# New order tables for the block loop of a graph network's middle part on one core

**Profile.** The page is one execution under the profiler, slowest core; times in us unless marked ns, Lnnn a source line. Parts: engine busy times, 40 slices in busy tenths (PEclk is TensorE's granted clock), DMA queues, the critical chain, the costliest instruction groups (busy, mean ns, idle before and its releaser), DMA issues.

```text
span 1105.3 us, 20437 instructions
## 1 busy us (share of the span) xinstructions
PE 1060.1 (96%) x6748; PEld 979.0 (89%) x6748; DVE 775.9 (70%) x1536; ACT 606.2 (55%) x1056; POOL 662.6 (60%) x845
## 2 busy tenths in 40 slices
PE   7999999899999999999999999999999989999797
PEld 7899897699988999889998899987899879999795
DVE  7899857856657566675666656765787877789735
ACT  7999675545431454214552135514588846898440
POOL 3232447755487555775657756579855796447781
PEclk9999999999999999999999999999999999999999
DMA  5200011422012220122101210232112301132101
GB/s 130 31 1 1 7 39 55 145 67 87 1 51 86 60 86 1 49 86 60 59 29 49 86 49 17 95 118 76 48 26 63 101 1 49 25 101 81 39 1 47
DMA packets 56706, 60.84 MB, mean 55 GB/s; under 512 B 30056, under 2 KB 30556, under 8 KB 56479
## 3 DMA queue, kind: packets, MB, share of 16 engines
q1 hardware_dynamic: 56344, 59.31, 17.6%
q10 hardware_dynamic: 260, 0.21, 0.1%
HBM read 51.44 MB, written 4.12 MB: 50 GB/s over the span
## 4 chain that ended last, share of the span: by engine, by line
PE 75%; ACT 7%; DVE 6%; POOL 5%; issue 3%; DMA 2%; DVEq 0%; POOLq 0%; SPq 0%; PEldq 0%; ACTq 0%
PE ps L408 41%; PE ps L1873 8%; PE ps L430 7%; PE ps L852 5%; PE ps L2270 3%; PE ps L2526 3%; PE ps L2198 2%; POOL w_lo L448 2%; ACT away L803 1%; PE ps L1328 1%; PE ps L1315 1%; PE ps L1847 1%; DMA w_raw<-L_gnn_wk 1%; ACT prob L504 1%; PE ps L2229 1%
## 5 line engine op out<-in xcount | busy, mean ns | idle before, releaser
L448 POOL TENSOR_TENSOR w_lo<-w_raw,w_hi 128x512 fp32r<-128x512 f32 x152 | 203.5, 1339 | 12.7
L408 PE MATMUL ps<-yt_hi,w_hi 128*128 128x314 f32 (+2 forms) x640 | 201.0, 314 | 2.2 <-POOL w_lo L448 1.2
L408 PE MATMUL ps<-yt_hi,w_lo 128*128 128x314 f32 (+2 forms) x640 | 196.8, 307 | 0.0
L408 PE MATMUL ps<-yt_lo,w_hi 128*128 128x314 f32 (+2 forms) x640 | 196.5, 307 | 0.0
L525 POOL TENSOR_SCALAR prob<-prob,rinv 125x628 f32<-125x628 f32 x160 | 126.8, 794 | 95.0 <-DVE rinv L512 85.7
L445 POOL TENSOR_SCALAR w_hi<-w_raw 128x512 fp32r<-128x512 f32 x152 | 100.3, 660 | 92.1 <-DMA w_raw<-L_gnn_wo 29.4
L471 ACT ACTIVATE pt_hi<-ps 125x625 fp32r<-125x625 f32 x148 | 99.7, 691 | 58.5 <-PE ps L430 57.4
L408 PEld LDWEIGHTS ps<-yt_hi,w_hi 128*128 128x128 f32 x640 | 120.8, 189 | 5.5 <-issue 3.1
L852 PE MATMUL ps<-oh_s,oh_d 125*125 125x314 bf16 x800 | 111.4, 300 | 10.0 <-DVE oh_s L705 6.7
L408 PEld LDWEIGHTS ps<-yt_hi,w_lo 128*128 128x128 f32 x640 | 120.9, 189 | 0.0
L408 PEld LDWEIGHTS ps<-yt_lo,w_hi 128*128 128x128 f32 x640 | 120.6, 188 | 0.2
(11 more groups left out here) (330 smaller groups left out, 2837.7 us busy)
## 6 DMA issues: line engine op xcount, KB each, us to landing
w_raw<-L_gnn_m_w SPq DMA_DIRECT2D x8, 1024.0 KB, 5.5
w_raw<-L_gnn_W SPq DMA_DIRECT2D x6, 1024.0 KB, 6.1
w_raw<-L_gnn_wv SPq DMA_DIRECT2D x4, 1024.0 KB, 6.3
w_raw<-L_gnn_wq SPq DMA_DIRECT2D x4, 1024.0 KB, 5.5
w_raw<-L_gnn_wk SPq DMA_DIRECT2D x4, 1024.0 KB, 7.6
w_raw<-L_gnn_wo SPq DMA_DIRECT2D x4, 1024.0 KB, 6.6
w_raw<-L_gnn_Wv SPq DMA_DIRECT2D x2, 1024.0 KB, 5.6
w_raw<-L_gnn_Wq SPq DMA_DIRECT2D x2, 1024.0 KB, 5.8
```

Of the source, the lines that this page charges most:

```text
L408: ins = pe.matmul(out_ap, lhs(i, kk), rhs(j, kk), start=kk == 0 and n == 0, stop=kk == count - 1 and n == 2)
L448: pool.tensor_tensor(w[slot][1][:, kk, 0:cols], w_raw[slot][:, kk, 0:cols], w[slot][0][:, kk, 0:cols].bitcast(FP32), ALU.subtract).then_in ...
```

**Starting point.**

| what | value |
|---|---|
| time, median of 3 runs | 1107.11 us (1106.68 to 1108.58) |
| profiled execution's own time | 1107.06 us |
| its span in the trace | 1105.3 us |
| TensorE (PE) busy | 1060.1 us, 96% |
| VectorE (DVE) busy | 775.9 us, 70% |
| GpSimd (POOL) busy | 662.6 us, 60% |
| ScalarE (ACT) busy | 606.2 us, 55% |

**Reference program.**

```python
for i in range(NUM_BLOCKS):                     # 4 blocks
    y = _cond_layer_norm(x, cond, s1_w[i], s1_b[i], b1_w[i], b1_b[i])
    y = _sparse_attention(y, src, dst, wq[i], bq[i], wk[i], bk[i], wv[i], bv[i], wo[i], bo[i])
    x = x + y
    y = _cond_layer_norm(x, cond, s2_w[i], s2_b[i], b2_w[i], b2_b[i])
    y = jax.nn.relu(y @ m_w1[i] + m_b1[i]) @ m_w2[i] + m_b2[i]
    x = x + y
```

**Change tried.** The four tables of the block loop are replaced; the set of operations, their code and their semaphores stay as they were. Operations change places within each engine's list, and skipped PSUM slots are added to `LOOP_PE`.

```diff
 LOOP_PE = """
-q0.0 q0.1 k1.0 k0.0 k0.1 k1.1 q1.0 s0_0 s0_1 s0_2 - q1.1 s0_3 q2.0 s0_4 t0_0 s1_0 - t0_1 q2.1 s1_1 t0_2 - k2.0
-t0_3 s1_2 t0_4 - k2.1 s1_3 pv0.0 t1_0 s1_4 pv0.1 s2_0 - t1_1 s2_1 q3.0 t1_2 q3.1 k3.0 k3.1 s2_2 t1_3 t1_4 s2_3
-pv1.0 s2_4 t2_0 t2_1 - pv1.1 s3_0 t2_2 s3_1 t2_3 s3_2 s3_3 t2_4 s3_4 pv2.0 t3_0 t3_1 pv2.1 t3_2 - t3_3 t3_4
-pv3.0 pv3.1 o0.0 n2_0 o0.1 - o1.0 o1.1 o2.0 n2_1 o2.1 a2_0 o3.0 o3.1 n2_2 n2_3 a2_1 a2_2 o4.0 o4.1 n2_4 a2_3
-f1.0 f2.0 a2_4 f0.0 f1.1 f0.1 f2.1 f3.0 f3.1 p0.0 n1_0 p1.0 p0.1 p1.1 p2.0 p2.1 p3.0 p3.1 a1_0 n1_1 p4.0 n1_2
-p4.1 a1_1 v0 n1_3 a1_2 v1 n1_4 a1_3 v2 a1_4 v3 v4
+- - q0.0 q0.1 k1.0 - k0.0 k0.1 - - q1.0 k1.1 - s0_0 q1.1 - - s0_1 - s0_2 - - s0_3 - - s0_4 - t0_0 - - q2.0 q2.1 - -
+t0_2 - k2.0 k2.1 - - s1_0 - - t0_1 - - t0_3 - - s1_1 - - s1_2 - - t0_4 - s1_3 - - s1_4 - pv0.0 t1_0 - s2_0 - - t1_1
+pv0.1 q3.0 q3.1 - - s2_1 - - k3.0 - t1_2 - - t1_4 - s2_2 k3.1 - - - t1_3 - s2_3 s2_4 - pv1.0 t2_1 t2_0 pv1.1 s3_0 -
+s3_1 t2_2 s3_2 - t2_3 - - s3_3 - t2_4 s3_4 pv2.0 - - t3_1 - - t3_0 pv2.1 - - t3_2 - t3_4 - - t3_3 - - pv3.0 pv3.1 -
+- o0.0 o0.1 - - o1.0 - - n2_0 o1.1 - - o2.0 - - n2_1 o2.1 - a2_0 o3.0 o3.1 - n2_2 - - a2_1 - n2_3 o4.0 - a2_2 o4.1
+- - n2_4 - a2_3 - - f1.0 - f0.0 a2_4 - f2.0 f1.1 f0.1 f2.1 - f3.0 f3.1 n1_0 - p0.0 p0.1 - - p1.0 p1.1 - n1_1 - -
+p2.0 p2.1 - - a1_0 - - p3.0 p3.1 - - n1_2 - - p4.0 p4.1 - - n1_3 - - a1_1 - - a1_2 - - v0 - n1_4 - - v1 - - a1_3 -
+- a1_4 - - v2 - v3 v4
 """.split()
 LOOP_DVE = """
-lo:k0 lo:q0 lo:k1 sc:s0_0 sc:s0_1 inv:s0_0 sc:s0_2 inv:s0_1 sc:s0_3 lo:q1 sc:s0_4 lo:t0_0 inv:s0_2 sc:s1_0
-lo:t0_1 inv:s0_3 sc:s1_1 inv:s0_4 lo:t0_2 inv:s1_0 lo:q2 sc:s1_2 lo:t0_3 lo:t0_4 sc:s1_3 inv:s1_1 lo:k2
...
+lo:q0 lo:k0 lo:k1 sc:s0_0 inv:s0_0 sc:s0_1 sc:s0_2 sc:s0_3 sc:s0_4 inv:s0_1 inv:s0_2 inv:s0_3 lo:t0_0 inv:s0_4
+lo:q2 lo:t0_2 lo:q1 lo:k2 sc:s1_0 lo:t0_1 sc:s1_1 sc:s1_2 lo:t0_3 inv:s1_0 inv:s1_1 inv:s1_2 lo:t0_4 sc:s1_3
...
 LOOP_ACT = """
-hi:q0 hi:k0 hi:k1 exp:s0_0 exp:s0_1 exp:s0_2 hi:q1 exp:s0_3 hi:t0_0 hi:t0_1 exp:s0_4 exp:s1_0 hi:t0_2 hi:q2
-exp:s1_1 hi:t0_3 hi:t0_4 exp:s1_2 hi:k2 hi:t1_0 exp:s1_3 hi:pv0 exp:s1_4 exp:s2_0 hi:t1_1 exp:s2_1 hi:q3
...
+hi:k0 hi:q0 hi:k1 exp:s0_0 exp:s0_1 exp:s0_2 exp:s0_3 exp:s0_4 hi:t0_0 hi:q2 hi:t0_2 hi:q1 hi:k2 hi:t0_1 hi:t0_3
+exp:s1_0 exp:s1_1 exp:s1_2 hi:t0_4 exp:s1_3 exp:s1_4 exp:s2_0 hi:t1_1 hi:t1_0 hi:pv0 hi:q3 hi:t1_4 hi:t1_2 hi:k3
...
 LOOP_POOL = """
-spo0 scale:s0_0 ws2 scale:s0_1 spo1 scale:s0_2 spo2 scale:s0_3 scale:s0_4 row1:0 scale:s1_0 row1:1 scale:s1_1
-row1:2 row1:3 scale:s1_2 scale:s1_3 row1:4 scale:s1_4 scale:s2_0 scale:s2_1 scale:s2_2 scale:s2_3 spp0
-scale:s2_4 spf0 spp1 scale:s3_0 scale:s3_1 scale:s3_2 scale:s3_3 scale:s3_4 spo3 rstd:n2_0 spf1 spp2 rstd:n2_1
-rstd:n2_2 spf2 spf3 rstd:n2_3 spp3 row2:0 rstd:n2_4 spv0 row2:1 row2:2 spv1 ws3 spv2 row2:3 rstd:n1_0
-rstd:n1_1 spq0 spv3 row2:4 rstd:n1_2 spq1 spq2 rstd:n1_3 rstd:n1_4 spk0 spk1 spq3 spk2 spk3
+spo0 spo1 scale:s0_0 row1:0 scale:s0_1 scale:s0_2 scale:s0_3 scale:s0_4 ws2 scale:s1_0 scale:s1_1 spo2 scale:s1_2
+scale:s1_3 scale:s1_4 row1:1 row1:2 row1:3 spo3 scale:s2_0 scale:s2_1 scale:s2_2 row1:4 scale:s2_3 scale:s2_4 spf0
+scale:s3_0 scale:s3_1 scale:s3_2 scale:s3_3 scale:s3_4 spf1 spp0 spp1 spp2 spf2 spf3 rstd:n2_0 rstd:n2_1 spp3
+rstd:n2_2 rstd:n2_3 row2:0 row2:1 row2:2 rstd:n2_4 spv0 ws3 row2:3 row2:4 spv1 spv2 spv3 rstd:n1_0 rstd:n1_1
+rstd:n1_2 spq0 rstd:n1_3 rstd:n1_4 spk0 spq1 spq2 spk1 spq3 spk2 spk3
 """.split()
```

More of the change, by code:

```diff
@@ new lines @@
+lo:q2 lo:t0_2 lo:q1 lo:k2 sc:s1_0 lo:t0_1 sc:s1_1 sc:s1_2 lo:t0_3 inv:s1_0 inv:s1_1 inv:s1_2 lo:t0_4 sc:s1_3
+sc:s1_4 inv:s1_3 inv:s1_4 sc:s2_0 lo:t1_1 lo:t1_0 lo:q3 sc:s2_1 lo:pv0 sc:s2_2 lo:t1_4 lo:t1_2 lo:k3 inv:s2_0
+inv:s2_1 sc:s2_3 inv:s2_2 sc:s2_4 lo:t1_3 lo:t2_1 lo:t2_0 inv:s2_3 inv:s2_4 sc:s3_0 sc:s3_1 lo:pv1 lo:t2_2 sc:s3_2
+sc:s3_3 inv:s3_0 inv:s3_1 sc:s3_4 lo:t2_4 lo:t2_3 inv:s3_2 inv:s3_3 lo:t3_1 inv:s3_4 lo:t3_0 lo:t3_2 lo:pv2 lo:t3_4
+lo:t3_3 lo:pv3 res:o0 st:o0 scl:n2_0 shift:n2_0 res:o1 st:o1 scl:n2_1 res:o2 st:o2 shift:n2_1 lo:a2_0 res:o3
@@ L159 @@
+scl:n2_2 st:o3 shift:n2_2 scl:n2_3 lo:a2_1 shift:n2_3 lo:a2_2 res:o4 st:o4 scl:n2_4 shift:n2_4 lo:a2_3 lo:a2_4
+lo:f1 lo:f0 lo:f2 lo:f3 res:p0 st:p0 scl:n1_0 res:p1 st:p1 shift:n1_0 scl:n1_1 shift:n1_1 res:p2 st:p2 lo:a1_0
+scl:n1_2 res:p3 shift:n1_2 st:p3 res:p4 st:p4 lo:a1_1 lo:a1_2 scl:n1_3 scl:n1_4 vb:v0 shift:n1_3 shift:n1_4 lo:a1_3
+vl:v0 vb:v1 vb:v2 lo:a1_4 vl:v1 vl:v2 vb:v3 vb:v4 vl:v3 vl:v4
 """.split()
 LOOP_ACT = """
-hi:q0 hi:k0 hi:k1 exp:s0_0 exp:s0_1 exp:s0_2 hi:q1 exp:s0_3 hi:t0_0 hi:t0_1 exp:s0_4 exp:s1_0 hi:t0_2 hi:q2
@@ L167 @@
+exp:s1_0 exp:s1_1 exp:s1_2 hi:t0_4 exp:s1_3 exp:s1_4 exp:s2_0 hi:t1_1 hi:t1_0 hi:pv0 hi:q3 hi:t1_4 hi:t1_2 hi:k3
+hi:t1_3 exp:s2_1 exp:s2_2 exp:s2_3 hi:t2_1 hi:t2_0 exp:s2_4 hi:pv1 hi:t2_2 hi:t2_3 exp:s3_0 exp:s3_1 hi:t2_4
+exp:s3_2 exp:s3_3 exp:s3_4 hi:t3_1 hi:t3_0 hi:t3_2 hi:pv2 hi:t3_4 hi:t3_3 hi:pv3 hi:a2_0 hi:a2_1 hi:a2_2 hi:a2_3
+hi:a2_4 relu:f1 hi:f1 relu:f0 hi:f0 relu:f2 hi:f2 relu:f3 hi:f3 hi:a1_0 hi:a1_1 hi:a1_2 hi:a1_3 hi:a1_4 vh:v0 vh:v1
+vh:v2 vh:v3 vh:v4
 """.split()
 LOOP_POOL = """
-spo0 scale:s0_0 ws2 scale:s0_1 spo1 scale:s0_2 spo2 scale:s0_3 scale:s0_4 row1:0 scale:s1_0 row1:1 scale:s1_1
```

**Outcome.** New time over old: 1.0123, so slower.

The changed kernel takes 1121.25 us (median of 4 runs, 1119.47 to 1125.6) against 1107.73 us before (4 runs): a ratio of 1.0123, 95% interval 1.01 to 1.0147, 13.5 us slower.

What follows compares the result with a forecast made beforehand. TensorE was taken to bound the block loop. From 1107.1 us, 11.7 us lost at three block boundaries less a net gain of 2 us gave about 1117 us, 8 in 10 between 1110 and 1122; slower 0.89.

Steps and rivals of the forecast that it cites:

- 9.2 us of waits to win back: TensorE's two largest waits from 190 to 760 us, 6.9 + 2.3 us; a new order can return little more.
- The block boundary: At three boundaries, query splits behind spk0 delay spq3 and spk3, so TensorE waits about 3.9 us each, 11.7 in all.
- the time at which the load lands against TensorE's need: Key weights' load hangs on p4; unchanged TensorE work to q0, so spq3 ends near 364.9 and holds q0 3.2 us.
- the 11.6 assumed: GpSimd's five splits after the key weights land keep their old pace, first beginning at 353.29, fifth ending near 364.9.
- The rest of the order: Work moved around a2_2 halves the waits for y, against a VectorE delay at rstd of n2_0; net gain 2 us.
- the feared delay of rstd: Six splits ahead of rstd of n2_0 in GpSimd's list delay VectorE there; counted within the net gain of 2 us.
- The other side: Splits at 2.0 us cost 1.9 a boundary, 5.7 in all; 9.2 of waits vanish: 1103.6 us; faster by over 0.2%: 0.05.

**Why the prediction was right in sum and wrong in its parts.**

**What happened.** The change made the kernel 13.5 us slower (1107.73 to 1121.25 us) because three steps in strictly ordered lists got behind a slow wait, in GpSimd's table twice and in ScalarE's once. With GpSimd's query pieces moved ahead of the key weights' wait, the block loop got 4.3 us shorter; with one bias addition put earlier, 6.3; with ScalarE's first two steps swapped back, 4.9; with all three moves 14.9, and the time was 1108.64 us against 1108.15 before.

**Direction and time: right.** The forecast was 1117 us, slower, from TensorE being the bound with only 9.2 us of waits to win back (3.0 of them lie ahead of the loop, where the tables don't act). TensorE was indeed the bound: with 3.7 us of its waits for the first key's low part taken away, the stretch from q0 to the first score got 3.5 us shorter, and with 4.9 us of its waits for probabilities taken away, the rest of attention got 5.5 us shorter.

**The block boundary: right in mechanism, mis-sized.** The step was that two query pieces put behind the first key piece, which waits for its load, hold q0 by 3.2 us and k1 by up to 1.1, 11.7 us in three boundaries. The traces show 1.17 us of idle ahead of q0 and 0.24 ahead of k1 at the first boundary, and moving the pieces gave back 4.3 us of loop, not 11.7. The wrong term was the time at which the load lands against TensorE's need. It was taken to be fixed by p4, and p4 to q0 does hold the same TensorE work; but the load took 7.8 us there before and 5.6 after (7.4 and 7.3 against 5.3 and 5.4 at the other two boundaries). The DMA views of the two kernels, 325 to 356 us (size, us from issue to landing), before:

```profile
w_raw<-L_gnn_wk SPq DMA_DIRECT2D x1, 1024.0 KB, 7.8
```

and changed:

```profile
w_raw<-L_gnn_wk SPq DMA_DIRECT2D x1, 1024.0 KB, 5.6
```

The five splits themselves took 11.1 us, close to the 11.6 assumed. So 2.2 of the 3.2 us were never lost. The first boundary was also the dearest: the fifth split of the kernel before ended 3.2 us behind the start of q0 there, but only 2.3 us behind it at the other two, and the forecast took the first for all three. What idle is left is not all the splits' either: at the first boundary spq3 ended 0.34 us after TensorE's last product ahead of q0 (365.14 against 364.80), and q0 started another 0.83 us later, which no row explains. In the old order GpSimd's last bias addition of the MLP, which releases a 250 KB row load, came right before p4's end, so that the row was issued 0.5 us ahead of the key weights (344.78 and 345.26); in the new one it was issued 15.5 us ahead of them (332.83 and 348.30). That this row made the old load slow fits, but was not tried apart.

**The rest of the order: missed.** The step was that outside the boundary the new tables bring a net gain of 2 us. Between projection and MLP they brought more, 3.8 us: the transpose a2_2 has the first part of the projection's last tile (o4) ahead of it now, and its wait of 0.96 us is gone in each block, though this move was not tried apart; the feared delay of rstd did not show in that stretch. But two losses were not in the sum; these are the terms that the forecast put at nothing. First, the last bias addition of the first half (row1:4) went from ahead of the last scaling of the second head (s1_4) to behind the third of the third (s2_2). SyncE issues the loads in the order of its list and waits for this addition before it loads the next bias row and then the MLP weights. So these came late, GpSimd stood 4.64 us at spf0, their first split in the second block, which its list puts ahead of the scalings of the fourth head, and TensorE waited 1.39 us for those (1.69 and 1.84 in the blocks beside it). Putting this one addition earlier removed the wait, and 6.3 us of loop. Second, ScalarE's list began with k0's high part instead of q0's. The 1.28 us load of its function table comes behind the wait of the first activation in the loop body; behind q0 it was hidden, behind k0 it stood ahead of the first scores, which waited 1.23 us in each of three blocks. Swapping the two removed that wait too, and the loop became 4.9 us shorter; the fourth block, which has no such load, never had the wait.

So a boundary term more than twice too large stood in for two causes that were not seen, and the forecast's time came out by compensation, which is luck.

**The other side** (all splits at 2.0 us and all listed waits gone, 1103.6 us) did not happen: the wait of 0.6 us a block for the low part of the transposed probabilities (pt_lo) stayed in every kernel.

**What to carry to other kernels.**

When only the order of steps changes, follow every wait in each list that is for something slow (a load, a table) and ask which step now stands behind it and who needs that step; include the list of the engine that issues the loads, since an addition that nobody needs soon can hold a load that somebody does. Here such a step cost 1.4 to 1.8 us of TensorE in each of three blocks although GpSimd was busy only 60%. A time that agrees doesn't show that its terms do: the stages have to be compared one by one.

**What the runs showed of the hardware.**

The function table's load is not hoisted out of the loop or ahead of the wait: it follows the wait for TensorE in each of the loop's three bodies, 1.28 us, and the activation starts 0.01 us after it ends (375.56 + 1.28 against 376.85). The Trainium skill, in "ScalarE: Activation LUTs", section "What ACT_TABLE_LOAD costs", puts the load at about 1283 ns, and this trace agrees; it adds a drain of about 1380 ns to a switch, of which these rows show nothing behind the load, ScalarE having been idle for 9.29 us ahead of it.

The same 1 MB weight load took 7.8 us in one kernel and 5.6 in another at the same place in the program, with a 250 KB load issued 0.5 us ahead of it in the first and 15.5 us ahead in the second; that the one made the other slow was not tried. With a bound of a few us at stake, a landing time read from one order doesn't hold for another.
